# The order of VectorE's turns and low parts for W1, and a product moved ahead of two others

**Trace summary.** The page is one execution under the profiler, slowest core; times in us unless marked ns, Lnnn a source line. Parts: engine busy times, 40 slices in busy tenths (PEclk is TensorE's granted clock), DMA queues, the critical chain, the costliest instruction groups (busy, mean ns, idle before and its releaser), DMA issues.

```text
span 359.7 us, 5473 instructions
## 1 busy us (share of the span) xinstructions
PE 343.0 (95%) x1822; PEld 300.4 (84%) x1822; DVE 233.3 (65%) x497; ACT 107.1 (30%) x194; POOL 48.8 (14%) x43
## 2 busy tenths in 40 slices
PE   0998899999999999999999999999999999999996
PEld 0998899988878998788888888888888888888884
DVE  3777999996528499796655655556457466366323
ACT  3443453410440365133231231232123123123200
POOL 2000000000050000070140050050040031022000
PEclk9999899999999999999999999999999999999999
DMA  8999921202400000605307206306405404504003
GB/s 206 219 224 214 171 57 38 58 0 102 123 2 0 0 3 0 124 16 184 77 2 230 44 0 211 63 0 193 80 0 174 100 0 158 116 0 151 0 0 117
DMA packets 35160, 31.06 MB, mean 86 GB/s; under 512 B 12198, under 2 KB 31178, under 8 KB 35146
## 3 DMA queue, kind: packets, MB, share of 16 engines
q1 hardware_dynamic: 34410, 30.10, 33.5%
q10 hardware_dynamic: 736, 0.79, 0.9%
HBM read 21.29 MB, written 9.58 MB: 86 GB/s over the span
## 4 chain that ended last, share of the span: by engine, by line
PE 82%; DVE 11%; DMA 4%; ACT 1%; issue 0%; SPq 0%; ACTq 0%; DVEq 0%
PE ps L466 21%; PE ps L468 21%; PE ps L467 21%; PE ps L540 6%; PE ps L502 5%; DMA raw<-in_L_cond_W 4%; PE ps L507 2%; DVE slots L939 2%; PE ps L535 2%; DVE w0m L939 1%; DVE w0m L934 1%; DVE turned L917 1%; DVE t L1004 1%; DVE w1f L921 1%; DVE w1g L921 1%; ACT w1f L715 1%
## 5 line engine op out<-in xcount | busy, mean ns | idle before, releaser
L502 PE MATMUL ps<-ar_m,w1f 128*128 128x304 f32 x128 | 33.2, 338 | 0.0
L466 PE MATMUL ps<-w1g,w0m 128*128 128x512 f32 (+1 forms) x80 | 29.0, 363 | 2.3 <-DVE w1g L921 2.3
L447 POOL TENSOR_TENSOR w1f<-x_turned_even,w1f 128x1024 fp32r<-128x1024 f32 x8 | 19.7, 2457 | 82.0 <-ACT w1f L715 82.0
L467 PE MATMUL ps<-w1g,w0m 128*128 128x512 f32 (+1 forms) x80 | 28.5, 356 | 0.0
L468 PE MATMUL ps<-w1g,w0m 128*128 128x512 f32 (+1 forms) x80 | 28.5, 356 | 0.0
L466 PE MATMUL ps<-w1f,w0m 128*128 128x256 f32 x64 | 19.0, 297 | 9.9 <-DVE w0m L934 9.9
L507 PE MATMUL ps<-ar_m,w1f 128*128 128x152 f32 x128 | 28.0, 239 | 0.0
L1091 DVE COPY ar_sum<-ps 128x272 f32<-128x272 f32 x8 | 3.5, 442 | 36.6 <-PE ps L571 36.6
L438 POOL TENSOR_TENSOR ar_m<-a_raw,ones 128x128 fp32r<-128x128 f32 x8 | 3.2, 403 | 172.3 <-DMA a_raw<-in_L_cond_lora_As 172.3
L715 ACT ACTIVATE outs<-ps 128x512 f32<-128x512 f32 x24 | 14.3, 598 | 41.0 <-PE ps L468 33.2
L466 PE MATMUL ps<-w0m,w1f 128*128 128x512 f32 x64 | 25.4, 398 | 0.0
(11 more groups left out here) (184 smaller groups left out, 908.1 us busy)
## 6 DMA issues: line engine op xcount, KB each, us to landing
out_y<-outs SPq DMA_DIRECT2D x32, 256.0 KB, 2.2
raw<-in_L_cond_W SPq DMA_DIRECT2D x58, 128.0 KB, 8.1
x_even<-in_x SPq DMA_DIRECT2D x32, 128.0 KB, 2.8
x_odd<-in_x SPq DMA_DIRECT2D x32, 128.0 KB, 3.2
b0w<-bw_scratch SPq DMA_DIRECT2D x32, 72.5 KB, 2.3
raw<-in_L_cond_W ACTq DMA_DIRECT2D x6, 128.0 KB, 4.8
bw_scratch<-bw_hi SPq DMA_DIRECT2D x1, 580.0 KB, 2.8
bw_scratch<-bw_lo SPq DMA_DIRECT2D x1, 580.0 KB, 3.9
```

What stands on the lines that cost most here:

```text
L447: nc.gpsimd.tensor_tensor(out=x_part(x_lo, t).rearrange("p k (b j) -> p b k j", b=4), in0=by_chunk(x_turned_blocks[t][:, :]), in1=x_part(x ...
L466: nc.tensor.matmul(out_, a_hi, b_hi, start=first, stop=False, skip_group_check=shared)
L467: nc.tensor.matmul(out_, a_hi, b_lo, start=False, stop=False, skip_group_check=shared)
L502: return nc.tensor.matmul(bank[:, 0:A_LO.stop], hi[:, k, :], ar_m[:, k, :], start=(k == 0), stop=(k == KT - 1))
```

**Timings so far.**

- time, median of 3 runs: 361.14 us (360.76 to 361.88)
- the profiled execution: time, span: 361.5 us, 359.7 us
- mean granted clock of TensorE: 0.994
- TensorE matmul busy: 343.0 us (95%)
- TensorE weight load busy: 300.4 us (84%)
- VectorE busy: 233.3 us (65%)
- ScalarE busy: 107.1 us (30%)
- GpSimd busy: 48.8 us (14%)
- TensorE's waits in the trace: 9.9 us for the first low part of W0, 2.3 us for a low part of W1, 1.3 us for `h_stack`

**Task.**

```python
def _L0(x, ids, W, b, lora_As, lora_Bs):               # x is (8, 256, 1024) float32
    base = jnp.einsum('bti,oi->bto', x, W) + b
    h = jnp.einsum('bti,bir->btr', x, lora_As[ids])     # rank 16, one adapter per batch row
    return base + 2.0 * jnp.einsum('btr,bro->bto', h, lora_Bs[ids])

def _L1(x, language_ids, W, Wr, A, B):                  # 8 experts of rank 16, top 2
    base = jnp.einsum('btd,od->bto', x, W)
    logits = jnp.einsum('btd,ed->bte', x, Wr) + 5.0 * one_hot(language_ids)
    gates = ...                                         # softmax of the two largest logits
    h = jnp.einsum('btd,erd->bter', x, A)
    return base + 2.0 * jnp.einsum('bter,bte,eor->bto', h, gates, B)

x = x + _L0(x, ...)
x = x + _L1(x, ...)
```

**Patch.** VectorE's loop over units 2 to 9 of W1 turns one unit and then makes the low part of the unit before. After the change it takes the units in pairs: turn, turn, low, low. ScalarE's four copies of the finished F banks, which stood behind all its high parts, now stand behind the high parts of units 4 to 7, one behind each. On TensorE, G of tile 2 stands ahead of H of tiles 0 and 1, so `M_READY`, the count of finished products at which a tile may be emptied, is 4 and 5 for tiles 0 and 1.

```diff
-        M_READY = (3, 4, 6, 8, 13, 14, 15, 16)
+        M_READY = (4, 5, 6, 8, 13, 14, 15, 16)
...
                         last.then_inc(m_summed, 1)
+            pe.wait_ge(first_copied, 1)
+            m_product(2, 0)
             pe.wait_ge(w1_lo_done, W1_LOADS)
             m_product(0, 1)
             m_product(1, 1)
...
             turn_ordered(B0T_BANKS, b0_turned)
             pe.wait_ge(first_copied, 2)
-            m_product(2, 0)
             m_product(2, 1)
             pe.wait_ge(b0t_lo_done, 2)
             pe.wait_ge(ar_lo_done, 2)
...
             for u in range(2, W1_LOADS):
                 w1_high(u)
-            for g in range(4):
-                act.wait_ge(first_summed, g + 1)
-                target = b12[:, 2 * g:2 * g + 2, 0:F] if g < 2 else f4[:, 2 * g - HALF:2 * g - HALF + 2, :]
-                copy(target, ps[:, g, :].rearrange("p (m n) -> p m n", m=2)).then_inc(first_copied, 1)
+                if 4 <= u < 8:
+                    g = u - 4
+                    act.wait_ge(first_summed, g + 1)
+                    target = b12[:, 2 * g:2 * g + 2, 0:F] if g < 2 else f4[:, 2 * g - HALF:2 * g - HALF + 2, :]
+                    copy(target, ps[:, g, :].rearrange("p (m n) -> p m n", m=2)).then_inc(first_copied, 1)
...
-            w1_turn(2)
-            for u in range(3, W1_LOADS):
+            for u in range(2, W1_LOADS, 2):
                 w1_turn(u)
-                w1_low(u - 1)
-            w1_low(W1_LOADS - 1)
+                w1_turn(u + 1)
+                w1_low(u)
+                w1_low(u + 1)
```

**Effect.** Run time stayed within half a per cent, down by 0.37%.

| | before | after |
|---|---|---|
| time, median | 360.87 us (359.06 to 361.88, 20 executions) | 359.42 us (358.97 to 359.83, 20 executions) |
| span of the profiled execution | 359.7 us | 357.7 us |
| mean granted clock of TensorE in it | 0.994 | 1.000 |

The ratio after to before is 0.9963, with an interval of 0.9952 to 0.9973: 0.37% faster. The spread shrank too: 2.8 us between the fastest and the slowest execution before, 0.9 us after.

What follows compares the result with a forecast made beforehand. TensorE, busy 95% of the span, was taken to set the end. The terms, 1.5 (G sooner) + 1.65 (clock) - 1.0 (new wait for B0's low part), were summed to 2.2 us less: 358.9 us, range 357.8 to 360.7.

Steps and rivals of the forecast that it cites:

- The earlier start of G, 1.5 us: TensorE before G of the first tile: with both turns first, unit 3's low part comes sooner, G starts 1.5 us sooner.
- The clock, 1.65 us in the sum: TensorE after its wait before G: the half clock goes away, half of about 3.3 us counted as gain, 1.65 us.
- The new wait for B0's low part, 1.0 us: TensorE before B0's product: with G of tile 2 moved ahead, it waits about 1.0 us for VectorE's low part.
- A fall of the clock in the changed kernel: TensorE in the changed kernel: its granted clock falling there; the prediction as given here states no size or chance.

Runs made afterwards that it cites:

- e1_pairs_alone: The kernel before with only VectorE's order turn, turn, low, low; TensorE's order and ScalarE's copies as before: 362.09 us, ratio to before 1.0032.
- e2_order_alone: The changed kernel with VectorE's old loop over W1 put back, G of tile 2 and ScalarE's copies still moved: 361.78 us, ratio to before 1.0032.
- e5_half_filled: The kernel before with 9 extra matmuls, whose result nobody reads, in TensorE's wait before G: 360.44 us, ratio to before 0.9998.
- e6_order_half_filled: The changed kernel with VectorE's old loop over W1 put back and 9 extra useless matmuls ahead of G: 360.80 us, ratio to before 1.0006.
- e3_bias_moved: The changed kernel with one of VectorE's bias steps moved from before tile 1's low parts to behind B0's low part: 358.15 us, ratio to before 0.9934.

**Why the prediction was right, and where a term was off.**

The prediction was 358.9 us (357.8 to 360.7), 2.2 us less, likely faster. Measured were 359.42 us, 1.45 us less by the medians: the direction and the range held, but the forecast gain was half as large again as the measured one. The forecast started from the median of the three runs then known, 361.14; that of 20 executions is 360.87.

**The main cause.** The kernel is faster because G (the 512 columns of the product that units 2 to 5 of W1 give) of the first tiles starts earlier, and H (the 392 columns from units 6 to 9) behind it does not wait for W1. It takes both parts. With VectorE's pairs alone the kernel took 362.09 us, 0.32% slower than before: TensorE waited only 0.34 us before G but then stood 3.08 us before H of tile 0, which needs the last low part of W1. With TensorE's new order alone (and ScalarE's copies moved, on which that order waits) it took 361.78 us, also 0.32% slower: it gained nothing and paid the new wait for B0's low part. Together they took 359.42 us. G of tile 2, 5.5 us of work that needs no later unit of W1, covers the wait that the pairs uncover: H of tile 0 starts at 52.41 us, and the last low part of W1 is ready at 50.11. What ScalarE's moved copies do by themselves was not run.

**The earlier start of G, 1.5 us.** Right. In the profiled executions G started 1.79 us sooner, of which 0.34 us is earlier data. With the new order of TensorE and the old one of VectorE, the clock kept up by matmuls without use, the kernel took 360.80 us; the pairs bring it to 359.42, 1.4 us less. In the trace both low parts run back to back, from 32.85 to 35.28 us, with ScalarE's high part ready in time (34.02 us).

**The clock, 1.65 us in the sum.** No run shows this term. It was the author's estimate for the half clock after TensorE's wait before G, half of about 3.3 us, as if TensorE did half its work in it, and all of it counted as gain. That the idling brings the half clock, the runs showed: with that wait filled or half filled by useless matmuls the clock fell in none of 23 executions. The term was mis-sized, and this is the step that failed. The windows of the kernel before at both ends of the half clock (columns as in the earlier trace rows), and matmuls of G at the lower and at the full clock:

```profile
37.00:38.00 1.00, 0.88 (x6) 0.88 (x7) 0.93 (x3) 0.05 (x1) 0.00 (x0) 0.86 1.14 213
41.00:42.00 1.00, 1.00 (x10) 1.00 (x9) 1.00 (x2) 0.60 (x1) 0.00 (x0) 0.94 1.26 206
```

```profile
38.09 0.42 PE L466 MATMUL ps<-w1g,w0m 128*128 128x256 f32 x1
38.30 0.41 PE L467 MATMUL ps<-w1g,w0m 128*128 128x256 f32 x1
...
41.35 0.28 PE L467 MATMUL ps<-w1g,w0m 128*128 128x256 f32 x1
41.47 0.28 PE L468 MATMUL ps<-w1g,w0m 128*128 128x256 f32 x1
```

With the 3 us at 0.50 between them that is an estimate of 3.4 us at 0.50: 0.28 + 3.00 + 0.12, where a window's mean of 0.86 is taken as 0.28 us at 0.50 and the rest at 1.00. In the profiled execution it had cost 1.48 us: the 96 matmuls of G of tiles 0 and 1 took 13.09 us before and 11.61 after. They have 256 columns each and were 0.12 us apart at a granted clock of 1.00 and 0.21 us at 0.50, which is 1.8 times and not twice as long, so that stretch did more than half its work; what makes this difference no run here shows.

More weighs that one profile was read as the kernel. Of 48 executions of the kernel before, 21 had the fall (mean granted clock 0.993 to 0.995, median 360.94 us) and 27 had not (0.998 to 1.000, median 360.29 us): whether the clock fell at all varied from execution to execution.

And the two groups lie only 0.65 us apart, though the fall cost 1.48 us of work. Where the clock stays up, TensorE in the old order reaches H of tile 0 before the last low part of W1: with the wait before G half filled by useless matmuls the trace lists 0.58 us of waiting there, and the kernel took 360.44 us, no faster than before. From the first matmul of G to the first of H it was 12.36 us there (36.66 to 49.02), which is 0.75 us more than the 11.61 of the changed kernel and 0.73 us less than the 13.09 with the fall; so the fall costs the old order about 0.7 us, as the two groups have it. No execution of the unfilled kernel before without a fall was profiled. Where G of tile 2 lies ahead of H, nothing absorbs the fall: in the new order of TensorE with the old one of VectorE, executions with the fall took 1.7 us more (362.38 against 360.69, five of each; whether later data in them adds to this was not measured).

So the change wins about 0.9 us over the executions without a fall and 1.5 us over those with one. Worked out from the rows as an estimate, that is 1.5 (G sooner) + 0.75 (the wait before H) - 1.2 (the new wait) = 1.1 us without a fall and 1.5 + 1.48 - 1.2 = 1.8 us with one; what makes the 0.2 to 0.3 us that are missing in both was not measured. The sum took the second case, in which the profiled execution lay, for every execution, and was 0.2 us too favourable both in what the fall had cost and in what the new wait costs.

**The new wait for B0's low part, 1.0 us.** The prediction said that G of tile 2, once moved, no longer covers VectorE's way to B0's low part. Right in place and kind, a little small. The trace lists 1.03 us of idling. From start to start, the matmul after the wait came 1.37 us behind the last one instead of 0.18, which is 1.19 us: the listed wait begins only at the listed end of the matmul before it, 0.34 us behind its start, while the matmuls of its kind before it stood 0.18 us apart. With one bias step of VectorE moved behind B0's low part, the wait is gone, none behind it grew, and the kernel took 358.15 us, 1.27 us less than the changed one by the medians and about 1.05 us less by the ratios to the runs of the kernel before beside each.

**A fall of the clock in the changed kernel.** It did not come: all 20 executions of the changed kernel had a mean clock of 0.998 to 1.000, though the profiled one idled 0.76 us before G and 1.03 us before B0's product.

**What to carry to other kernels.**

When work is made ready sooner for one stage, look for what the next stage waits for: here G started 1.5 us earlier, and without 5.5 us of independent matmuls moved behind it all of it became a wait one stage later. When independent work is moved, ask what it had been covering at its old place; here it had covered VectorE's way to B0's low part, and one bias step moved away would have won another 1.0 to 1.3 us. And a half clock seen in one profile is the cost in that execution only: take the mean granted clock of many executions before it goes into a sum at full size.

**What the runs showed of the hardware that I had not expected.**

The length of a wait alone did not tell whether the clock fell. It fell to 0.50 after 2.26 us of idling in the kernel before and was 1.00 around a wait of 1.28 us later in the same execution (142 to 145 us); in the profiled execution of e1_pairs_alone it stayed at 1.00 through a wait of 3.08 us and what followed (windows from 47.00 to 54.00 us), while half of that kernel's executions had a mean clock of 0.994 to 0.995. With TensorE's wait before G filled, or half filled, by matmuls of no use, none of 23 executions of the kernel before showed the fall.

At a granted clock of 1.00 the matmuls stood 121, 178 and 228 ns apart for 256, 392 and 512 columns (G of tiles 0 and 1 after, 11.61 us for 96; H of tile 2 before, 4.28 us for 24; G of tile 2 after, 5.47 us for 24).

The arrival of one W1 unit of 512 KB, unit 3, moved between 30.67 and 31.70 us over the eight profiled executions, with the same loads ahead of it (the start of VectorE's first instruction on it, listed with a wait for that data of 0.79 to 1.58 us). The end of TensorE's wait before G moved with it: G started 5.42, 5.42, 5.43 and 5.42 us behind the arrival with VectorE's old order (before, e2_order_alone, e5_half_filled, e6_order_half_filled) and 3.97 us behind it with the pairs (after, e1_pairs_alone, e3_bias_moved); how much of the spread of 2.8 us of the kernel before comes from it was not measured.
